# One wait of TensorE for the banks of both products, gate and up, of a mixture-of-experts chunk

### Which function is being tuned?

```python
x = x + _L0_attn_ref(_layernorm(x), ...)        # delta rule over chunks, 16 heads of 8
x = x + _L0_ffn_ref(_layernorm(x), ...)
...
scores = softmax(x_flat @ gate_w.T)             # 8 experts, top 2
gu = jnp.einsum('nh,eih->nei', x_flat, experts_gate_up)
g, u = (gu[..., :I], gu[..., I:])               # I = 176
h = jax.nn.silu(g) * u
expert_out = jnp.einsum('nei,ehi->neh', h, experts_down)
out = jnp.einsum('neh,ne->nh', expert_out, w)
shared = silu(x_flat @ shared_gate_w.T) * (x_flat @ shared_up_w.T) @ shared_down_w.T
return out + sigmoid(x_flat @ shared_expert_gate_w.T) * shared
```

### What does the change do?

The function that makes TensorE wait for the bank of a product is called for the gate product twice, for its own bank and for that of the up product behind it, and for the up product not at all. The other items (`x2T`, `logitsT`, `logits`, `down`) wait as before. Matmuls, their order and all other engines stay as they are.

```diff
                 bank = ps_f[q % FFN_BANKS]
 
-                if q >= FFN_BANKS:
-                    p, m = q - FFN_BANKS, n
-                else:
-                    p, m = max(r for r in range(len(FFN)) if r % FFN_BANKS == q), n.back(1)
-                who = FFN[p][-1]
-                pe.wait_ge(ffn_act if who == "act" else ffn_dve, done(m.at(per(FFN, who), turn(FFN, p))))
+                def empty(q):
+
+                    if q >= FFN_BANKS:
+                        p, m = q - FFN_BANKS, n
+                    else:
+                        p, m = max(r for r in range(len(FFN)) if r % FFN_BANKS == q), n.back(1)
+                    who = FFN[p][-1]
+                    pe.wait_ge(ffn_act if who == "act" else ffn_dve, done(m.at(per(FFN, who), turn(FFN, p))))
+
+                if name != "up":
+                    empty(q)
+                if name == "gate":
+                    empty(q + 1)
                 if name == "x2T":
```

### What did one profiled run look like?

How to read it: one execution, slowest core, us unless ns; L and a number is a source line. 1 busy time by engine, 2 the same in 40 slices (tenths; PEclk the granted TensorE clock), 3 DMA queues, 4 the chain that set the end, 5 groups by cost and what they waited for, 6 DMA issues and landing times.

```text
span 1470.2 us, 44281 instructions
## 1 busy us (share of the span) xinstructions
PE 1311.3 (89%) x16560; PEld 993.9 (68%) x16560; DVE 1149.2 (78%) x2202; ACT 768.1 (52%) x1829; POOL 860.9 (59%) x1332
## 2 busy tenths in 40 slices
PE   2537699999999999999999999999999999999987
PEld 1123568677776868677686867777686777768776
DVE  4475879798897979798797979888797988977542
ACT  3223355656465555656465565645555565645354
POOL 0417366574756757474676657475674747567233
PEclk9998699999999999999999999999999999999999
DMA  3000000000000000000000000000000000000000
GB/s 155 0 8 2 1 2 2 16 2 17 2 17 2 17 2 2 16 3 19 2 16 2 2 16 2 17 2 19 2 16 2 2 17 2 10 2 9 2 8 8
DMA packets 5409, 16.28 MB, mean 11 GB/s; under 512 B 576, under 2 KB 576, under 8 KB 4800
## 3 DMA queue, kind: packets, MB, share of 16 engines
q1 hardware_dynamic: 5184, 13.28, 2.5%
HBM read 9.09 MB, written 4.19 MB: 9 GB/s over the span
## 4 chain that ended last, share of the span: by engine, by line
PE 39%; DVE 31%; issue 19%; ACT 6%; POOL 3%; DVEq 1%; ACTq 0%; POOLq 0%
DVE X L890 9%; DVE tmp L888 8%; PE ps_prep L432 6%; PE ps_f L393 6%; PE ps_f L395 4%; PE ps_f L394 4%; DVE cv L853 3%; PE ps_b L491 2%; PE ps_f L563 2%; PE ps_prep L427 2%; PE ps_f L564 2%; DVE xn L820 2%; DVE x2n L820 2%; DVE hid L997 2%; PE ps_w L476 1%
## 5 line engine op out<-in xcount | busy, mean ns | idle before, releaser
L997 DVE TENSOR_TENSOR hid<-silu,ps_f 128x512 f32<-128x512 f32 x240 | 164.2, 685 | 123.8 <-PE ps_f L395 96.8
L1105 POOL TENSOR_TENSOR UF<-Uh 128x128 f32<-128x128 f32 x64 | 36.8, 575 | 379.0 <-ACT Uh L682 379.0
L393 PE MATMUL ps_f<-x2T_high,w_low 128*128 128x512 f32 (+1 forms) x496 | 239.4, 483 | 16.6 <-DVE hid L997 13.4
L735 ACT ACTIVATE silu<-ps_f 128x512 f32<-128x512 f32 x240 | 141.3, 594 | 201.0 <-PE ps_f L395 141.8
L729 ACT ACTIVATE wsum<-ps_f,mixw 128x128 f32<-128x128 f32 x576 | 163.1, 369 | 126.7 <-PE ps_f L564 126.6
L890 DVE TENSOR_TENSOR X<-X,tmp 128x960 f32<-128x960 f32 (+14 forms) x240 | 203.1, 846 | 9.3 <-issue 4.7
L888 DVE TENSOR_TENSOR tmp<-G,X 128x960 f32<-128x960 f32 (+14 forms) x240 | 191.3, 797 | 21.3 <-POOL G L1086 13.2
L563 PE MATMUL ps_f<-w_all,hid 128*128 128x128 f32 x1024 | 200.3, 277 | 1.5 <-DVE hid L997 0.9
L564 PE MATMUL ps_f<-w_all,hid 128*128 128x128 f32 x1024 | 198.8, 276 | 0.0
L394 PE MATMUL ps_f<-x2T_low,w_high 128*128 128x512 f32 (+1 forms) x496 | 197.1, 397 | 0.0
L395 PE MATMUL ps_f<-x2T_high,w_high 128*128 128x512 f32 (+1 forms) x496 | 196.7, 397 | 0.0
(11 more groups left out here) (130 smaller groups left out, 2572.3 us busy)
## 6 DMA issues: line engine op xcount, KB each, us to landing
xin<-in_x SPq DMA_DIRECT2D x16, 256.0 KB, 2.7
out_y<-x SPq DMA_DIRECT2D x16, 256.0 KB, 2.1
hid<-in_split SPq DMA_DIRECT2D x1, 1925.0 KB, 12.6
w_all<-in_weights SPq DMA_DIRECT2D x1, 1352.5 KB, 8.4
c_all<-in_consts SPq DMA_DIRECT2D x1, 1243.0 KB, 5.4
hid<-in_split SPq DMA_DIRECT2D x1, 256.0 KB, 5.6
```

What stands on the lines that cost most here:

```text
L393: pe.matmul(o, lhs[1], rhs[0], start=True, stop=False)
L997: dve.tensor_tensor(hid[:, k, :], silu[:, k % 2, :], bank[:, :], ALU.mult).then_inc(ffn_dve, 1)
```

### What were the times without the change?

| | |
|---|---|
| time, median of 3 (lowest, highest) | 1476.96 us (1474.71, 1478.28) |
| the profiled execution: time, span | 1472.02 us, 1470.2 us |
| PE busy, matmuls | 1311.3 us (89%), 16560 |
| DVE busy | 1149.2 us (78%) |
| ACT busy | 768.1 us (52%) |
| POOL busy | 860.9 us (59%) |
| TensorE clock granted, mean | 0.981 |
| chain that ended last, by engine | PE 39%, DVE 31%, issue 19%, ACT 6%, POOL 3% |

### What happened to the run time?

The edit cost 2.5% of the run time.

| | before | after |
|---|---|---|
| time, median (lowest, highest) | 1476.93 us (1474.71, 1478.28) | 1513.62 us (1509.70, 1515.49) |
| ratio, 95% interval | | 1.0246 (1.0222 to 1.0271) |
| profiled execution: time, span | 1472.02, 1470.2 us | 1515.49, 1513.6 us |
| PE busy | 1311.3 us | 1326.2 us |
| DVE, ACT, POOL busy | 1149.2, 768.1, 860.9 us | 1151.0, 769.5, 858.7 us |

The kernel is 36.7 us slower. TensorE does the same 16560 matmuls, yet is busy 15 us longer. That is the first sign that something besides waiting has changed: the same matmuls ran longer.

A forecast was written before the change was run, and what follows sets the result against it. It took the chain of waits through chunk 4's late SiLU, then TensorE, to set the time. 15 x 1.6 = 24 us, less 1 us absorbed, on the kernel before gave 1500 us, 8 times in 10 between 1489 and 1508.

The forecast's parts named there:

- No gain from the waits removed: TensorE, up products: 15 waits a step go, but a wait already met costs nothing that shows, so no gain counted.
- Where the cost arises, and that it lies on the path: Gate of chunk 5 and the replication (line 491) land behind chunk 4's late SiLU, on the chain of waits: about 1.6 us.
- The way to the other side: VectorE, not TensorE, sets a step's pace; its backlog swallows the 1.6 us, smoother pairs win a little: 1475 us; no separate chance.
- Its size, 1.6 us in each of 15 steps: At chunk 5: 0.70 us for the gate product and 0.89 us for the replication, about 1.6 us, counted 15 times.
- 24 less 1: Sum of 24 us at chunk 5, less 1 us that later waits of TensorE on VectorE absorb.
- The late gate of chunk 1 costs nothing: Gate of chunk 1 starts some 0.4 us later each step, but gate of chunk 2 waits for VectorE: nothing counted.
- That chunk 5 is the only costly place: Only the late SiLU of chunk 4, ahead of gate of chunk 5, was given a cost: 24 us in all.
- The sum is 15 x 1.6 = 24 us: Total delay at chunk 5: about 1.6 us of product and replication behind the SiLU, 15 times, 24 us.

The follow-up runs named there:

- the replication first: Against the full change, TensorE does the replication of U before gate of chunk 5, not behind it; other engines keep their order: 1505.29 us, 1.0205 of before.

### Why was the prediction right or wrong?

The direction was right, the size was not: 1500 us with a range up to 1508 us was forecast, and 1513.6 us were measured. The main cause of the loss is that TensorE, which works in order, now stands 1.7 us before the gate product of chunk 5 until the late SiLU of chunk 4 has emptied a bank that this product does not need. This costs twice: what it used to do in that time now lies behind the SiLU (1.37 us in each of 14 steps, 19 us), and in some steps it goes on at half clock. With the merged wait taken from chunks 5 and 6 alone the kernel took 1484.1 instead of 1513.6 us, and its ordinary steps were again as long as before the change. (An ordinary step is one of the first 14 without low clock and without the loop's jump back.)

- **No gain from the waits removed.** Right. With 13 of 15 waits merged and chunks 5 and 6 as before, eleven of the twelve steps without a jump back had the same length to 0.04 us, the twelfth was 0.15 us shorter. A wait that is already met cost no time on TensorE there.
- **Where the cost arises, and that it lies on the path.** Right. The chain of waits runs from the table load (1.28 us) and the SiLU (0.61 us) through gate of chunk 5 and the replication into up of chunk 5. From the start of this SiLU to the matmuls of line 427 it was 2.44 us before (697.56 to 700.00) and 3.84 us after (715.41 to 719.25), and each ordinary step became 1.37 us longer, so later waits gave nearly nothing back. The way to the other side, that VectorE sets the pace and its backlog swallows the delay, is thereby out.
- **Its size, 1.6 us in each of 15 steps.** Somewhat too large: 1.37 us in 14 steps, 19 us where 24 less 1 were forecast. The product and the replication do take 1.61 us ahead of up of chunk 5 (716.06 to 717.67), but the stretch from there to line 427 became 0.21 us shorter (1.58 instead of 1.79 us).
- **The late gate of chunk 1 costs nothing.** Right in the ordinary steps: from the activation `share` to the SiLU of chunk 4 it was 12.90 us before and after, and merging chunk 5 alone gave the same ordinary steps as merging all.
- **That chunk 5 is the only costly place.** Wrong twice. With every chunk but 5 merged the kernel took 1503.8 us, as gate of chunk 6 then waits 1.20 us for the SiLU of chunk 5. The two hold TensorE against the same run of ScalarE, so the larger one counts and not their sum, and this did not change the forecast. The last step did: there the products of all chunks follow each other at once, and with the change each next gate waits for a SiLU that it used to overlap. A pair of gate and up took 1.72 us instead of 1.39, about 4 us in all. With the wait merged for chunk 5 alone, the time from step 14 to the end was 0.8 us longer than before, with all merged 7.2 us, low clock included.
- **The step that failed: "The sum is 15 x 1.6 = 24 us".** The sum counted the order only and had no term for the clock, as if TensorE came out of the new idle stretch at the speed with which it went in. The stretch of 1.75 us was followed in 5 of the 14 steps that have it by some 3.4 us at a granted clock of 0.50 (1.2 instead of 2.4 GHz), which cost such a step 1.6 us more. With that stretch filled by useless products the ordinary steps stayed as they were, those with low clock lost 1.6 us, and the kernel took 1498.1 us. That this is within 2 us of the forecast is in part luck: the forecast had too much for the steps and nothing for the end. Over a whole run the granted clock gives an estimate of the size: 1 - 0.9715 of 1512 us is 43 us and 1 - 0.980 of 1474 us is 29 us, so about 14 of the 36.7 us are clock, counting low clock wherever it fell. The 23 us left agree with the order: 19 us at chunk 5 and 4 us in the last step. Only about 8 us of low clock stood right behind the wait of chunk 5 in the profiled execution; the rest fell at the start, at the loop's jump back and at the end. The Trainium skill, "TensorE: Matmul & The Clock Gate", section "A second HAM failure mode: psum-queue depth-cycling", tells of short idle times between groups of matmuls that make the clock swing between its two levels and cost throughput. This trace agrees: the engine waited for a PSUM bank here, and its matmuls of 512 columns then started 0.41 to 0.43 instead of 0.23 us apart.
- **A second missing term: the loop's jump back.** Even with chunks 5 and 6 left alone the kernel was 7.5 us slower than before. In its profiled execution the excess lies in the two steps that hold the loop's jump back (2.7 and 3.1 us) and at the end (4.7 us). At the first jump back TensorE stood 2.22 instead of 0.66 us with nothing shown to wait for, and low clock followed. The prediction had no term for that. TensorE has 874 semaphore instructions with the change and had 799 before; that its instructions therefore come late after the jump was not tested, and the cause stays open. In the profiled execution of the full change these two steps hold 6.5 us beyond the order and beyond the low clock behind the wait.

### What carries over to other kernels?

Merging waits on an engine that works in order makes the first instruction wait for the latest of them; look for each pair in which the second wait is the late one, and count all that stands on that engine between them. When several such places wait for the same busy stretch of another engine, take the largest and not the sum, and expect the next one to appear when one is mended. If the new wait leaves TensorE idle for as long as here, 1.7 us, look at the granted clock behind it, and give the forecast a term for it. Look also at the last steps, where other work no longer lies between: a wait that is met in all other steps can cost there at every turn.

### What did the runs show of the hardware?

- Behind an idle stretch of 1.7 to 1.8 us between dense matmuls the granted clock fell to 0.50 for 3.4 us, but not always: in 5 of the 14 steps with this wait in the kernel after and in 3 of 14 with only chunk 5 merged (1.82 us). Behind stretches of 1.20 us (gate of chunk 6) and 0.35 us (the filled wait) it never did. Why it fell in just these steps stays open.
- 32 more products of 0.70 us (96 matmuls), 28 of them in that stretch, made the kernel 15.5 us faster, against the same kernel without them.
- At the loop's jump back TensorE stood for up to 3.2 us at a time with no releaser shown. In the first such step this added up to 1.4 us in the kernel with the filled wait, 2.4 us in the kernel before and 4.6 us with the replication first; the step took 86.65, 85.51 and 91.25 us. It did not follow the number of semaphore instructions: the first has 870, the second 799, the third 874.
